# Four loads of the turned attention tile issued by ScalarE instead of SyncE

### What does this kernel compute?

```python
h = jnp.maximum(_layernorm(x), 0.0)
R = adj + jnp.eye(N); R = R / R.sum(-1, keepdims=True)
Z, Xf, Xa = 0, h, h
for n in range(2):
    A = _top_p_attention(Xa, W1, W2, W3)   # softmax(q k^T), top-p 0.9, rows rescaled
    Xf = R @ Xf
    Xa = A @ Xa
    Z = Z + Xf @ U1[n].T + Xa @ U2[n].T
out = x + _layernorm(h + Z) * ln_g + ln_b
```

### Which lines change?

The four loads of half 0 leave SP's stream. ScalarE issues them on its own queue, after the second sum over tile b+1 and before it waits for the row maximum of tile b+2 for its exponential. The conditions for the loads are the same: the four stores of the half have landed, and TensorE has read the half of the tile before. SP keeps the stores, the adj pieces and the loads of half 1.

```diff
@@ SyncE, body @@
                 if tile(b - 1):
                     store_turned(G - 1, 0)
                     pieces(first_piece[n, b] + RING - places(n, b - 1)[3])
                     store_turned(G - 1, 1)
-                    load_turned(G - 1, 0)
                     pieces(first_piece[n, b] + RING)
                     load_turned(G - 1, 1)
@@ ScalarE @@
+            def load_turned(G, h):
+
+                act.wait_ge(m_stored[h], 64 * (G + 1))
+                if G > 0:
+                    act.wait_ge(attn_read, 2 * (G - 1) + h + 1)
+                for a in range(4):
+                    act.dma_start(AT[32 * a:32 * a + 32, h * HALF:(h + 1) * HALF],
+                                  t_s[G % 2, h, :, a].rearrange("c j b x -> c (j b x)")).then_inc(at_in[h][G % 2], 16)
...
                     powers(n, b, LAST)
                 if tile(b + 1):
                     sign_sum(n, b + 1, MID)
+                if tile(b - 1):
+                    load_turned(G - 1, 0)
                 if tile(b + 2):
                     q = (G + 2) % 4
                     act.wait_ge(rowmax_ready, G + 3)
```

### What did one profiled run look like?

The page is one execution under the profiler, slowest core; times in us unless marked ns, Lnnn a source line. Parts: engine busy times, 40 slices in busy tenths (PEclk is TensorE's granted clock), DMA queues, the critical chain, the costliest instruction groups (busy, mean ns, idle before and its releaser), DMA issues.

```text
span 2630.8 us, 37178 instructions
## 1 busy us (share of the span) xinstructions
PE 2305.1 (88%) x10052; PEld 1939.6 (74%) x10052; DVE 2178.9 (83%) x5558; ACT 1813.3 (69%) x1265; POOL 1194.5 (45%) x2952
## 2 busy tenths in 40 slices
PE   6879999999999999999976999989599999999834
PEld 3458887888888888887765878868487788878734
DVE  6498888888988888888715999988899999988983
ACT  3677777777787777777129777768478777877630
POOL 0134444444444444445003565545455555665452
PEclk9989999999999999999988999989799999999977
DMA  4247777777777777876792777757377767776644
GB/s 155 74 125 184 192 186 204 211 187 188 193 205 201 186 193 192 212 206 175 191 293 87 194 201 209 202 143 191 104 197 209 204 177 196 192 194 182 173 107 104
DMA packets 710707, 474.85 MB, mean 180 GB/s; under 512 B 556256, under 2 KB 627488, under 8 KB 693984
## 3 DMA queue, kind: packets, MB, share of 16 engines
q1 hardware_dynamic: 710368, 471.43, 66.8%
HBM read 305.63 MB, written 165.68 MB: 179 GB/s over the span
## 4 chain that ended last, share of the span: by engine, by line
issue 36%; POOLq 17%; DVE 16%; PE 13%; SPq 5%; POOL 5%; DMA 4%; DVEq 4%
POOLq L492 17%; PE psA L661 9%; DMA AT<-t_s 4%; DVEq L834 4%; SPq L374 3%; DVE M L924 3%; DVE cand L931 3%; DVE E L1136 2%; DVE E L1008 2%; POOL thr L526 2%; PE psR L642 2%; DVE M L1125 2%; SPq L385 1%; PE psL L618 1%; PE psL L619 1%
## 5 line engine op out<-in xcount | busy, mean ns | idle before, releaser
L661 PE MATMUL psA<-XA,AT 128*128 128x256 f32 x4096 | 953.4, 393 | 183.0 <-DMA AT<-t_s 183.0
L661 PEld LDWEIGHTS psA<-XA,AT 128*128 128x128 f32 x4096 | 827.5, 203 | 294.6 <-DMA AT<-t_s 199.9
L642 PE MATMUL psR<-XB,adj 128*128 128x257 f32 (+1 forms) x4096 | 912.4, 380 | 0.0
L642 PEld LDWEIGHTS psR<-XB,adj 128*128 128x128 f32 x4096 | 778.2, 190 | 116.0 <-DMA adj<-adj_dram 0.3
L761 ACT ACTIVATE sink<-E,thr 128x4096 uint8<-128x4096 f32 x192 | 712.2, 3709 | 215.8 <-DVE thr L909 109.7
L768 ACT ACTIVATE sink<-E,thr 128x4096 uint8<-128x4096 f32 x192 | 712.3, 3710 | 15.0 <-issue 0.4
L1136 DVE TENSOR_SCALAR_CACHE_REDUCE E<-psL 128x1024 f32<-128x1024 f32 x256 | 309.1, 1220 | 115.4 <-PE psL L619 104.5
L931 DVE MAX8 cand<-M 128x8 f32<-128x256 f32 x1040 | 352.2, 411 | 4.9 <-issue 0.2
L806 ACT ACTIVATE E<-E,negmax 128x4096 f32<-128x4096 f32 x64 | 237.0, 3704 | 159.6 <-DVE negmax L1189 159.6
L924 DVE SCALAR_TENSOR_TENSOR M<-E,thr 128x2048 f32<-128x2048 f32 x130 | 305.5, 2351 | 28.4 <-POOL thr L530 23.1
L618 PE MATMUL psL<-K,qt 128*128 128x512 f32 x512 | 229.8, 449 | 91.1 <-DVE E L1136 69.9
(11 more groups left out here) (175 smaller groups left out, 1977.5 us busy)
## 6 DMA issues: line engine op xcount, KB each, us to landing
adj<-adj_dram SPq DMA_DIRECT2D x512, 256.0 KB, 8.6
t_s<-M SPq DMA_DIRECT2D x512, 256.0 KB, 4.1
AT<-t_s SPq DMA_DIRECT2D x512, 256.0 KB, 6.2
qt<-q_s SPq DMA_DIRECT2D x64, 128.0 KB, 9.5
XB<-x_dram SPq DMA_DIRECT2D x4, 1024.0 KB, 9.8
zf<-x_s SPq DMA_DIRECT2D x32, 128.0 KB, 9.6
y_s<-y_t SPq DMA_DIRECT2D x32, 128.0 KB, 9.6
z_s<-z_t SPq DMA_DIRECT2D x32, 128.0 KB, 1.9
```

The source lines that it names most:

```text
L642: last = nc.tensor.matmul(psR[:, 0:w], adj[:, j % RING, k * P:(k + 1) * P], XB[:, jt, 0:w], start=False, stop=(jt == NT - 1))
L661: last = nc.tensor.matmul(psA[:, 0:D], lhs[:, h, j // 2, j % 2], XA[:, jt, 0:D], start=(jt == 0), stop=(jt == NT - 1))
```

### How fast was the old version?

| what | value |
|---|---|
| time, median of 3 runs | 2645.26 us (2642.74 to 2646.95) |
| profiled execution | 2632.61 us, its span 2630.8 us |
| TensorE (PE) busy | 2305.1 us, 88% |
| VectorE (DVE) busy | 2178.9 us, 83% |
| ScalarE (ACT) busy | 1813.3 us, 69% |
| GpSimd (POOL) busy | 1194.5 us, 45% |
| packets of all DMA queues | q1 takes 66.8% of 16 engines' span, 180 GB/s in all |
| AT loads, issue to landing | 512 of them, 256 KB each, median 6.2 us |

### What was predicted before the run?

The prediction took TensorE (busy 1081 of 1130 us) to bound step 0 and VectorE (1060 of 1180 us) step 1. It summed 2645 + 25 - 25 + 4 - 12 to about 2637 us, range 2606 to 2664 us.

### Did it help?

The edit cost 2.3% of the run time.

The changed kernel takes 2702.16 us (median of 4 runs, 2698.69 to 2707.46) where the kernel before takes 2644.0 us (2633.35 to 2646.95): 1.0229 times the time, 95% interval 1.0195 to 1.0263, 58 us slower. The profiled execution has a span of 2705.6 us, 74.8 us more than before.

What follows compares the result with a forecast made beforehand.

Steps and rivals of the forecast that it cites:

- The loads keep the issue and landing that they had, and no other transfer changes: Step 0, regular tile: by the same issue and landing, half 0 arrives about 0.8 us later, following ScalarE's later start.
- ScalarE cannot issue earlier, so the half comes 0.8 us later and 25 us are lost in step 0, which other tiles give back: Step 0: 0.8 us later costs 25 us over 31 tiles; tiles where VectorE was late return 25 of 49 us.
- VectorE can mostly absorb a delay of the exponential of up to 2.67 us; 4 us remain: Step 0: 1.9 us stall a tile, mostly absorbed by VectorE's 5.5 us a tile outside busy time; 4 us not absorbed.
- In step 1 TensorE's waits for AT shrink, and VectorE gains 12 us of it: Step 1: TensorE's 114 us of AT waits shrink; VectorE sees at most 18.4 us of that, counted as 12 us.
- The rival: Step 0: adjacency pieces share bandwidth, VectorE's turn is late, TensorE waits 1 us more on 31 tiles: 2668 us; slower 0.30.

### Why was the prediction wrong?

The forecast was 2637 us with a range of 2606 to 2664 us; measured were 2702 us, 58 us above the kernel before. The main cause is a wait that the forecast has no term for: VectorE's wait for the stores of the turned tile's second half, 4.7 us in all before and 150.0 us after. With the listing of the next tile moved to a buffer of its own, so that VectorE need not wait there, the changed kernel went from 1.0229 to 0.991 of the time before, some 84 us, while the same buffer in the kernel before changed nothing (1.0006). In that run the exponential was also 0.45 us less late in step 0; at the price that a longer delay had there (2.84 us a tile for 59.8 us in all), that is an estimated 10 of the 84 us.

- **The loads keep the issue and landing that they had, and no other transfer changes.** This is the step that failed ("by the same issue and landing the half arrives"): it left the stores of half 1 at nothing. SP's one stream had put the loads of half 0 behind these stores; on ScalarE's queue they start 1.0 us after the first of them. A store then landed 7.4 us after its issue instead of 4.3 us, a load of half 0 after 6.2 us instead of 5.1 us (medians). Before, the last store had landed 2.2 us (step 0) and 1.6 us (step 1) before VectorE overwrites what it reads; now the four together take some 4 us longer, and VectorE waits for them in nearly every tile, by up to 3.9 us. The Trainium skill, page "DMA: Bandwidth & Descriptors", section "Issuing engines are not separate DMA queues", states that transfers started by different engines run on the same 16 DMA engines and interleave, and that a second issuer saves only issue time. The landing times here agree with the interleaving.
- **ScalarE cannot issue earlier, so the half comes 0.8 us later and 25 us are lost in step 0, which other tiles give back.** Wrong too. The loads wait for the landing of the half-0 stores, not for ScalarE's sum: they go out 6.5 us after SP began these stores, 3.4 us earlier than the 9.9 us of before. With the own buffer one tile's loads went out from 1128.64 us while the sum ran until 1130.93 us. Half 0 was complete 15.8 us after that beginning instead of 18.2 us (medians of step 0). Where the wait for the stores was taken out, step 0 became 39 us shorter than before (1122.7 to 1083.4 us), although the exponential came 0.9 us later; the forecast had counted nothing for the two together.
- **VectorE can mostly absorb a delay of the exponential of up to 2.67 us; 4 us remain.** Mis-sized by more than ten times. The kernel before with 2.8 us of extra work in ScalarE ahead of the exponential, its result not used, and no load moved, took 1.0237 of the time, some 62 us; with the own buffer 1.0201, some 53 us. VectorE's idle time in step 0 was not free slack: VectorE turned the tile later, and TensorE's wait for AT between the first and the last exponential of that step rose from 43.6 to 57.0 us in the kernel that had the extra work alone. In the changed kernel the exponential is less late than in these runs (1.73 against 2.44 us in step 0), so this price is not its own.
- **In step 1 TensorE's waits for AT shrink, and VectorE gains 12 us of it.** The waits did shrink, from 65.4 to 10.7 us between the first and the last exponential of the step, and VectorE's wait for the product, 18.4 us there, is gone from the list of its larger waits. The 114 us that the forecast read include 45.8 us behind the last exponential, where nothing shrank. The gain did not come: 70.5 us of waiting for stores took its place and step 1 became 45 us longer, and even without that wait it was 10 us longer than before.
- **The rival** named shared transfers and a late turn, and 2668 us. Its cause was near the truth, with the wrong transfers and the wrong victim: adjacency pieces and TensorE, instead of the half-1 stores and VectorE. TensorE did wait 29.1 us for adjacency pieces, for which the list of before has no wait; with the wait for the stores taken out 1.5 us were left.

So the late stores turn a gain of 0.9% into a loss of 2.3%, but for about 10 us that I put down to the exponential. The gain of 0.9%, some 24 us, is what the earlier half 0 gives less what the later exponential costs. These two were not separated: the run with the same buffer, ScalarE's 2.8 us of work and all loads on SP took 1.0201, but its exponential was later than with the loads on ScalarE. The kernel with loads on ScalarE and the wait for the stores, but without any delay of the exponential, was not measured either: the run that issued the loads behind the exponential also moved them in time. So the delay's share inside the changed kernel stays open.

### What carries over to other kernels?

One queue that issues in program order also keeps transfers apart in time. Before you move some of them to another engine's queue, list what they will now run together with, and who waits for those: not only the reader of the moved data, but also whoever wants to overwrite the source of a store. And a wait that is short in the profile (4.7 us here) can be a deadline that is only just met: here the stores had landed 2.2 and 1.6 us before their source was overwritten. Look at how long before its need each transfer lands, not only at the waits.

### What did the runs show of the hardware?

- Two queues in flight stretch each other: stores of 256 KB that landed in 4.3 us (median) took 7.4 us beside four loads of 256 KB from the other queue, and these took 6.2 us instead of 5.1 us. The loads of the second half, which before ran beside those of the first, took 4.7 us instead of 7.8 us. Where both halves of AT were loaded at once, in the kernel that issued the loads behind the exponential, TensorE had half 0 only 12.3 us after its first issue.
- ScalarE's queue issued loads while an activation was running (from 1145.41 us, with the sum busy until 1146.00 us, in the kernel that issued them behind the exponential), and an exponential already ahead of them started without a gap. An activation behind them waited for the issue, in the changed kernel: four issues took 2.79 us, and ScalarE was idle for 2.98 us before its exponential.
